# A recommender tower on one core: layer 1 moved between the halves of the pair products, and a one-element write between one-hots

## What was changed

VectorE no longer waits for its own last one-hot before it writes the next; it writes one element of an unused tile between two of them. The second half of layer 1 of tiles 0 and 1 goes between the two halves of the next tile's pair products, layer 2 goes behind them, and layers 2 and 3 of tile 2 go ahead of the pair products of tile 3, with nine matmuls whose result isn't used in the place of layer 2. In the first tile the last group is transposed one look-up earlier. VectorE's order follows; its dense copy and lone product of tile 1 go behind the last one-hots.

```diff
     RELS = 5
     ROWS_AHEAD = [0, 7, 14]
     WARM = 3
-    PAUSE = 1
+    BUSY = 9
 
 
     ONES_BY = [sum(HCS[:k]) for k in range(NH + 1)]
@@ -106,7 +106,7 @@
     LONE_GROUP = [5, 3, 3, 3]
     assert all(len(slots_of(t, q)) < 4 for t, q in enumerate(LONE_GROUP)) and set(LONE) <= set(SLOTS[0] + SLOTS[1])
 
-    AFTER = [[0], [1], [2], [3], [4], [5]]
+    AFTER = [[0], [1], [2], [3], [4, 5], []]
     assert len(AFTER) == NF and sum(AFTER, []) == list(range(GROUPS[0]))
     assert sorted(sum(SLOTS, [f for f in HOT if FROM[f] == 0])) == list(range(NV))
 
@@ -166,6 +166,7 @@
         hot_part = sb("hot_part", [HP, 2, 2, HC, D], fp32r)
         idle = sb("idle", [P, 1])
         filling = sb("filling", [P, 1])
+        between = sb("between", [1, ONES_BY[NH]])
         lone_product = sb("lone_product", [P, P])
         lone = sb("lone", [1, 2 * P])
         denseT = sb("denseT", [P, 2, P])
@@ -542,8 +543,8 @@
                 if k >= 2:
                     dve.wait_ge(hot_done, k - 1)
                 for c in range(HCS[k]):
-                    if c > 0 and c % PAUSE == 0:
-                        dve.wait_ge(one_hot_set, ONES_BY[k] + c)
+                    if c > 0:
+                        nc.vector.memset(between[:, ONES_BY[k] + c:ONES_BY[k] + c + 1], 0.0)
                     nc.vector.tensor_scalar(one_hot_of(k, c), hot_rel[:, k % RELS, 0:wide(k)], float(c), None,
                                             ALU.is_equal).then_inc(one_hot_set, 1)
 
@@ -609,10 +610,11 @@
                 nc.vector.tensor_copy(y[:, :, t], y_psum(t)).then_inc(y_set, 1)
 
             for k in range(NF):
+                if k == NF - 1:
+                    lone_product_of(0)
                 one_hots(k)
                 split_low(k)
             dense_of(0)
-            lone_product_of(0)
             one_hots(6)
             split_low(6)
             one_hots(7)
@@ -622,34 +624,34 @@
             dve.wait_ge(wd_in, 32)
             nc.vector.tensor_tensor(w1_sum[:], w1_dense[:, 0], w1_dense[:, 1], ALU.add).then_inc(wsum_set, 1)
             pairs_out(0, 1)
-            dense_of(1)
-            lone_product_of(1)
             one_hots(8)
             split_low(8)
+            lone_product_of(1)
+            dense_of(1)
+
+            pairs_out(1, 0)
             h1_out(0)
-
-            pairs_out(1, 0)
             slots_out(2, 0)
+            pairs_out(1, 1)
             h2_out(0)
-            pairs_out(1, 1)
             dense_of(2)
             lone_product_of(2)
             y_out_of(0)
+
+            pairs_out(2, 0)
             h1_out(1)
-
-            pairs_out(2, 0)
             slots_out(3, 0)
+            pairs_out(2, 1)
             h2_out(1)
-            pairs_out(2, 1)
             dense_of(3)
             lone_product_of(3)
             y_out_of(1)
             h1_out(2)
+            h2_out(2)
+            y_out_of(2)
 
             pairs_out(3, 0)
             pairs_out(3, 1)
-            h2_out(2)
-            y_out_of(2)
             h1_out(3)
             y_out_of(3)
 
@@ -773,6 +775,11 @@
                 if t < NT - 1 and N2 - 1 in parts:
                     last.then_inc(mlp2_done, N2)
 
+            def busy(n, into):
+
+                for _ in range(n):
+                    nc.tensor.matmul(into, ident[:], ident[:], start=True, stop=True)
+
             def layer3(t):
                 if t < NT - 1:
                     pe.wait_ge(hot_set, NH)
@@ -812,43 +819,44 @@
             look_up(8)
             transposes(1, 3)
             transposes(1, 4)
-            layer1_pairs(0, 1)
 
             grams(1, 0)
             transposes(2, 0)
+            layer1_pairs(0, 1)
+            grams(1, 1)
+            transposes(2, 1)
             layer2(0, (0,))
             layer2(0, (1,))
-            grams(1, 1)
-            transposes(2, 1)
             layer1_dense(1)
             transposes(2, 2)
+            layer1_pairs(1, 0)
             layer3(0)
-            layer1_pairs(1, 0)
             transposes(2, 3)
             transposes(2, 4)
-            layer1_pairs(1, 1)
 
             grams(2, 0)
             transposes(3, 0)
+            layer1_pairs(1, 1)
+            grams(2, 1)
+            transposes(3, 1)
             layer2(1, (0,))
             layer2(1, (1,))
-            grams(2, 1)
-            transposes(3, 1)
             layer1_dense(2)
             transposes(3, 2)
+            layer1_pairs(2, 0)
             layer3(1)
-            layer1_pairs(2, 0)
             layer1_pairs(2, 1)
             transposes(3, 3)
+            layer2(2, (0,))
+            layer2(2, (1,))
             transposes(3, 4)
+            layer3(2)
 
             grams(3, 0)
             layer1_dense(3)
             grams(3, 1)
-            layer2(2, (0,))
-            layer2(2, (1,))
+            busy(BUSY, tp[0][:, 0])
             layer1_pairs(3, 0)
-            layer3(2)
             layer1_pairs(3, 1)
             layer2(3, (0, 1))
             layer3(3)
```

## What the kernel has to compute

```python
e = jnp.stack([tbl_0[ids[:, 0]], ..., tbl_25[ids[:, 25]]], axis=1)     # 512 x 26 x 128
sd = jnp.einsum('bfd,bd->bf', e, dense)
ss = jnp.einsum('bfd,bgd->bfg', e, e)
iu, ju = jnp.triu_indices(26, k=1)
h = jnp.concatenate([dense, sd, ss[:, iu, ju], dense], axis=1)
h = jnp.maximum(h @ W_top1 + b_top1, 0.0)                              # 512 wide
h = jnp.maximum(h @ W_top2 + b_top2, 0.0)                              # 256 wide
y = h @ W_top3                                                         # 1 wide
```

## The kernel as it stood

| | before |
|---|---|
| time, median of 3 runs | 123.99 us (123.72 to 124.59) |
| the profiled execution: its time, its span | 120.75 us, 118.5 us |
| TensorE matmul busy | 99.8 us (84%) |
| VectorE busy | 78.9 us (67%) |
| ScalarE busy | 68.4 us (58%) |
| GpSimd busy | 70.9 us (60%) |
| granted TensorE clock | 1.0 throughout |
| chain that ended last | VectorE 53%, TensorE 28%, issue 12%, ScalarE 5% |
| of it: VectorE one-hots (L547) | 29% |
| of it: TensorE layer 1 (L753) | 14% |
| of it: VectorE pair copies (L395, L390) | 15% |
| indirect gathers, median from issue to landing | 2.7 us |

### Profiler output for the unedited kernel

The page is one execution under the profiler, slowest core; times in us unless marked ns, Lnnn a source line. Parts: engine busy times, 40 slices in busy tenths (PEclk is TensorE's granted clock), DMA queues, the critical chain, the costliest instruction groups (busy, mean ns, idle before and its releaser), DMA issues.

```text
span 118.5 us, 3631 instructions
## 1 busy us (share of the span) xinstructions
PE 99.8 (84%) x1482; PEld 81.5 (69%) x1482; DVE 78.9 (67%) x217; ACT 68.4 (58%) x168; POOL 70.9 (60%) x80
## 2 busy tenths in 40 slices
PE   4478899979998699798969999399997695795992
PEld 4155587557676388797858898189885693695890
DVE  3399999999999999999950189911499601757111
ACT  5973399975946708999407084925348515744101
POOL 3777777767777777877777777677777600000000
PEclk9999999999999999999999999999999999999999
DMA  3999999873657997212212112122121100000000
GB/s 63 292 237 243 246 203 224 192 167 89 183 154 202 226 232 191 57 44 66 50 44 66 50 48 68 44 65 54 48 72 46 44 22 0 6 6 0 0 6 1
DMA packets 6078, 12.00 MB, mean 101 GB/s; under 512 B 2525, under 2 KB 3041, under 8 KB 6046
## 3 DMA queue, kind: packets, MB, share of 16 engines
q1 hardware_dynamic: 3772, 7.10, 24.6%
q0 software_dynamic: 2272, 4.66, 15.9%
q10 hardware_dynamic: 18, 0.02, 0.1%
HBM read 11.62 MB, written 0.00 MB: 98 GB/s over the span
## 4 chain that ended last, share of the span: by engine, by line
DVE 53%; PE 28%; issue 12%; ACT 5%; ACTq 1%; DVEq 0%
DVE one_hot L547 29%; PE mlp L753 14%; DVE pairs L395 10%; DVE pairs L390 5%; PE gram L726 4%; DVE hot_part L556 4%; PE gram L718 2%; ACT w_pair L475 2%; DVE vecT L592 2%; PE gram L698 2%; PE tp L667 2%; PE tp L768 2%; DVE vecT L595 1%; ACT vecT L435 1%; PE mlp L740 1%
## 5 line engine op out<-in xcount | busy, mean ns | idle before, releaser
L333 POOL DMA_INDIRECT emb<-in_tbl,ids_sb x71 | 70.0, 986 | 22.4 <-issue 20.7
L698 PE MATMUL gram<-one_hot,hot_part 125*128 125x512 f32 (+1 forms) x152 | 37.9, 396 | 2.7 <-DVE hot_part L556 1.9
L547 DVE TENSOR_SCALAR one_hot<-hot_rel 125x512 fp32r<-125x512 f16 (+1 forms) x76 | 33.3, 438 | 4.2 <-ACT hot_rel L407 1.9
L698 PEld LDWEIGHTS gram<-one_hot,hot_part 125*128 125x128 f32 x152 | 27.9, 195 | 10.7 <-DVE hot_part L556 4.4
L753 PE MATMUL mlp<-pairs,w_pair 128*128 128x128 f32 x160 | 19.4, 278 | 5.5 <-DVE pairs L395 5.5
L753 PEld LDWEIGHTS mlp<-pairs,w_pair 128*128 128x128 f32 x160 | 18.4, 192 | 6.6 <-issue 6.6
L435 ACT COPY vecT<-tp 128x384 f32<-128x384 f32 (+3 forms) x25 | 17.7, 798 | 0.1
L395 DVE COPY pairs<-gram 27x80 f32<-27x80 f32 x64 | 15.4, 241 | 1.0
L419 ACT CAST hot_part<-hot_tab 125x1024 fp32r<-125x1024 f32 (+2 forms) x9 | 9.5, 1053 | 10.1 <-PE gram L698 6.6
L425 ACT COPY vecT<-gram 128x512 f32<-128x512 f32 (+1 forms) x11 | 11.2, 1064 | 7.0 <-PE gram L698 7.0
L726 PE MATMUL gram<-vecT 128*32 128x26 f32 x896 | 12.2, 194 | 3.5 <-ACT vecT L435 2.2
(11 more groups left out here) (46 smaller groups left out, 55.2 us busy)
## 6 DMA issues: line engine op xcount, KB each, us to landing
hot_tab<-in_tbl SPq DMA_DIRECT2D x7, 448.0 KB
emb<-in_tbl,ids_sb POOLq DMA_INDIRECT x71, 2.7
hot_tab<-in_tbl SPq DMA_DIRECT2D x2, 560.0 KB
w_dense<-in_W_top SPq DMA_DIRECT2D x2, 256.0 KB
w<-in_W_top SPq DMA_DIRECT2D x1, 512.0 KB
hot_tab<-in_tbl SPq DMA_DIRECT2D x7, 52.0 KB
dense<-in_r_dense_features SPq DMA_DIRECT2D x1, 256.0 KB, 8.4
hot_tab<-in_tbl SPq DMA_DIRECT2D x2, 65.0 KB
```

Source lines behind the costliest of these rows:

```text
L333: nc.gpsimd.indirect_dma_start(emb[:, t % 2, COLD.index(f), :], None, tables[f], bass.IndirectOffsetOnAxis(ids_sb[:, t, f:f + 1], 0)).then ...
L547: nc.vector.tensor_scalar(one_hot_of(k, c), hot_rel[:, k % RELS, 0:wide(k)], float(c), None, ALU.is_equal).then_inc(one_hot_set, 1)
L698: last = nc.tensor.matmul(hot_psum(k), hot_part[:, k % 2, part, c, :], one_hot_of(k, c), start=(part, c) == steps[0], stop=(part, c) == st ...
```

## Expected

VectorE was taken to bound the kernel up to about 61 us, then TensorE. Gains of 2.2, 0.6 and 0.3 us sum to 3.1, cut to about 2.1 by unmoved gathers: 121.9 us, 8 in 10 between 120.5 and 123.9.

## Timing with the edit

Change in run time: +3.7%.

The changed kernel took 125.14 us (median of 4 runs, 124.26 to 125.80), the kernel before 123.85 us beside it (4 runs, 122.02 to 124.59). The ratio is 1.037, with a 95% interval of 1.029 to 1.045: slower. The profiled execution took 125.80 us, with a span of 123.6 us, where the one before had 120.75 and 118.5 us.

What follows compares the result with a forecast made beforehand.

Steps and rivals of the forecast that it cites:

- VectorE bounds the first 61 us: Start to about 61 us: VectorE's one-hots and splits make up nearly all of the chain of waits; then TensorE bounds.
- an unwaited one-hot with its write costs 0.41 us: VectorE's one-hots: 0.41 us a pair against 0.46 to 0.49; 3 us over 67 pairs, of which 2.2 counted.
- The dense copy and the lone product leave the path and give 0.6 us: VectorE before the last look-up: these two operations leave the path, for another 0.6 us.
- The gathers don't move: Last gather still issued at 93.2 us, landing at 96.8; caps the gain ahead of tile 3 at 1.4 to 1.8 us.
- the denser VectorE slows the gathers: GpSimd's gathers: slowed by the denser VectorE, an alternative within the slower case; slower by over 1% had chance 0.12.
- the strongest way to the other side: Memset doesn't overlap (67 x 0.13 us) or gathers slow; ends near 130 us; slower by over 1% had chance 0.12.
- Two waits for pair copies of 1.93 us: TensorE in the middle tiles: two waits of 1.93 us go, replaced by waits for ScalarE's last slot copies.
- the middle and the end give 0.3 us: Middle tiles and tail: waits removed and added, layer 2 of tile 2 exposed, its layer 3 off the tail; together 0.3 us.
- its 2.1 us: Whole kernel: total gain, 1.4 to 1.8 us ahead of tile 3 and 0.5 us behind it.

## Looking back

### Why the prediction was wrong

The forecast was 121.9 us, faster; the kernel became slower, 125.14 us.

**The main cause** is that GpSimd's gathers are held up by one unbroken run of VectorE's one-hots. In the changed kernel VectorE starts the last feature's ten one-hots straight after its pair copies; a gather that had begun 0.41 us earlier then takes 3.39 us instead of 0.94, and the next 1.99 us. That puts the 32 gathers behind them 3.49 us later, and the last is issued at 98.5 us instead of 93.2. The number that shows it: with the one-element writes alone in the kernel before, no gather beside those one-hots took over 1.84 us and the ratio to the kernel before was 0.983 (0.970 to 0.997); with the same kernel and only VectorE's dense copy and lone product moved behind the ten one-hots, as the change has them, the gather of 3.39 us appeared, the ratio was 1.028 (1.018 to 1.038), and the time was 124.56 us where it had been 121.80. TensorE waited 9.9 us for gathers there, and 3.7 us without the move. With VectorE's waits put back at those ten one-hots alone, the changed kernel lost the long gather and took 123.41 us instead of 125.14; its executions (121.34 to 127.32 us) scatter over those of the whole change, so in the new order the size of the effect is less sure.

The long gather doesn't explain why the forecast gain is missing. No kernel without it was shown to be faster than the kernel before: the writes alone took 121.80 us, against 120.35 to 121.95 us of that kernel's lowest six executions beside them; the new order with the waits kept took 123.80 us; the changed kernel with nine waits back 123.41 us, and with the two copies put back ahead 123.51 us, against 123.62 and 121.45 us of the kernel before beside each. Slower gathers over the whole first half, the lower clock and a cost of the new order took the rest, as the points below show.

Point by point:

- *VectorE bounds the first 61 us, and an unwaited one-hot with its write costs 0.41 us.* The first holds. The cost was 0.35 us: the write takes 0.06 us, where 0.15 was estimated, and hides behind the one-hot. VectorE was done with the sixth feature's one-hots at 33.2 us instead of 35.8.
- *The dense copy and the lone product leave the path and give 0.6 us.* They left it, and that is the move that cost most: they had stood between the pair copies and the ten one-hots, so that these began at another moment of GpSimd's gathers. The sum priced them by their length alone.
- *The gathers don't move.* This is the step that failed: the last was issued at 98.5 us instead of 93.2, and even with the writes alone at 96.2 us. The prediction used their last issue, 93.2 us, as a fixed floor, and put "the denser VectorE slows the gathers" only into the strongest way to the other side, which with slower had a chance of 0.12. The trace of before had a hint that wasn't used: gathers took 0.94 or 1.04 us beside one-hots, and one-hots of 0.66 us stood among those of 0.43. That looks like two engines that already hold each other up.
- *Two waits for pair copies of 1.93 us* (1.93 and 1.89 in the trace) *go, and the middle and the end give 0.3 us.* The waits went, from 5.5 to 1.0 us, and the stretch behind the last pair products shrank from 13.2 us (105.30 to 118.5) to 12.45 us (111.15 to 123.6). But the order alone measured 1.009 (1.003 to 1.016): besides the 2.05 us of layer 2 that came out of the shadow, a wait of 1.9 to 2.3 us stands in tile 3's pair products in every kernel with the new order, and 0.7 us in those with the old. The sum had no term for it. It ends 1.3 to 1.6 us after a transfer on an instruction queue in all eight kernels, so it is probably a wait for TensorE's own instructions; no run tried that.
- *The clock.* The prediction counted every matmul at full rate. After TensorE's waits for gathers around 80 us the granted clock averaged 0.77 between 80 and 95 us, and half of layer 1 took 3.87 us instead of 2.40: 1.5 us on top of the wait. A second drop stood behind the 1.92 us wait at 104 us, where the 64 matmuls of the last pair products took 3.31 us, and 2.08 us in the kernel with the order alone. The forecast also took its 2.1 us off a median of 123.99 us, while its rows came from an execution of 120.75 us at full clock. The kernel before scatters with the clock as well: of 25 executions, the five with a mean granted clock of at least 0.999 took 120.35 to 122.62 us, and the twelve at 0.972 or less 122.63 to 127.45 us.
- *The early transposes* of tile 0's last group made TensorE wait 2.90 us for gathers, up to 37.7 us. Put back late, the kernel still took 125.17 us, ratio 1.030: what it costs early was not what set the end. With the two copies put back ahead but the early transposes kept, this wait was 3.36 us and the clock fell behind it, in an execution of 125.35 us; so it can cost once the long gather is gone. By how much on average stays open.

Of the 5.3 us by which the last gather came later, the long gather accounts for some 2.3: with the writes alone the last gather was 3.0 us late without it (96.2 us), of which 2.00 us had gathered before the ten one-hots, as 1.97 us had in the changed kernel. With the new order and all waits kept, the last gather was 2.4 us late as well (95.6 us), so either part of the change can delay the gathers.

The Trainium skill describes such an effect on the page "SBUF — State Buffer", section "SBUF: two separate sides": VectorE and GpSimd share a pair of ports to this memory under an exclusive lock, and while VectorE runs an operation in a 2-port mode, GpSimd can't write the descriptors of a transfer that it issues. The trace agrees that a gather stalls beside one-hots; that they run in such a mode and that it is this lock, no run isolates. The page has the lock held for one instruction; here the gather didn't end until 0.13 us after ten one-hots and nine writes in a row, 3.39 us from its start, and the measurement decides.

### What to carry to other kernels

A wait of an engine for itself can be of use to a neighbour: before taking it out, list what runs beside that stretch, and look in the trace for operations of mixed length on both engines (here 0.94 and 1.04 us, 0.43 and 0.66 us), a possible mark of two that hold each other up. A stream of gathers whose last lands an estimated 1.4 us before it is needed isn't a fixed floor but a second critical path, so any delay on its engine belongs in the sum, with the slower matmuls that follow a starved TensorE. Where a run of short operations must be dense, keep its pauses in the one place where a gather would be caught, rather than everywhere or nowhere: nine waits of 67 took the 3.39 us gather away, though that kernel too was no faster than the one before.

### What was not expected of the hardware

- A one-element write took 0.06 us on VectorE, began 0.01 us after the one-hot before it in the timeline, and left one-hots of 512 columns 0.35 us apart.
- Ten one-hots of 384 columns with writes between them ran 0.28 us apart for 2.85 us, without one of 0.51 us among them, while a gather stood still for 3.39 us. The same ten, begun 0.11 us after a gather's start instead of 0.41 us, had two slowed ones (0.54 and 0.51 us), and the gathers beside them took 0.98 to 1.04 us. In three kernels a start 0.41 to 0.42 us after a gather's gave 3.39 us within 0.01 us, so it is repeatable and not chance. Runs of eight or ten such one-hots that began 0.03, 0.11 or 0.32 us after a gather's start left it at 0.94 to 1.04 us, and so did a run of 512 columns 0.40 us after (0.95 us). But of the runs with writes only the three long ones came straight behind the pair copies, so whether the moment or what VectorE did before decides was not separated.
- A wait of TensorE that no semaphore explains (0.66 to 2.34 us) ended 1.3 to 1.6 us after a transfer on an instruction queue, in all eight kernels.
